# Layer 1's output stage as a pipeline of single tiles, and a ring of twenty end rows in layer 1's pass

## The diff under test

In `edge_phase` the ring `ends` has four slots of `per` steps each: one step for layer 0, as before, and five for layer 1. There a store takes the rows of five steps at once, and ScalarE waits for a slot's store only at the first of its five steps. `layer1_output_phase` is written anew: each engine has a loop over slots `s`, in which it works on tiles `s + 1` to `s - 4` by kind of operation. The statistics, the square root, the reciprocal and the normalisation are made tile by tile, a result is stored as soon as it is there, the factors have four buffers in place of two, and TensorE reads the one-hot types where they lie, without GpSimd's copies. `counts` stays as it is, once for five tiles.

```diff
--- before.py
+++ after.py
 HOTA = 3
 METAR = 4
 METAR1 = 6
-ENDR = 4
+ENDS_GROUP = (1, 5)
+ENDS_SLOTS = 4
 SUMS = 3
...
         ring = METAR if layer == 0 else METAR1
+        per, slots = ENDS_GROUP[layer], ENDS_SLOTS
+        ENDR = per * slots
         scale = DK ** -0.5 if layer == 0 else 1.0
         kv = sb("kv", [128, KVRING, 2, KVW], FP)
...
-        ends_stored = [sem(f"ends_stored{u}") for u in range(ENDR)]
+        ends_stored = [sem(f"ends_stored{u}") for u in range(slots)]
...
-                if j is not None:
+                if j is not None and j % per == per - 1:
+                    u = (j // per) % slots
                     sp.wait_ge(ends_ready, j + 1)
-                    sp.dma_start(g.sums[j], ends[P:P + 2, j % ENDR, :]).then_inc(ends_stored[j % ENDR], 16)
-            for u in range(ENDR):
+                    sp.dma_start(g.sums[j - per + 1:j + 1].rearrange("k e w -> e k w"),
+                                 ends[P:P + 2, u * per:(u + 1) * per, :]).then_inc(ends_stored[u], 16)
+            for u in range(slots):
                 sp.wait_ge(ends_stored[u], 16 * (STEPS // ENDR))
             for u in range(2):
                 sp.wait_ge(stat_stored[u], 32 * (NB // 2))
...
-                    if j >= ENDR:
-                        act.wait_ge(ends_stored[j % ENDR], 16 * (j // ENDR))
+                    if j >= ENDR and j % per == 0:
+                        act.wait_ge(ends_stored[(j // per) % slots], 16 * (j // ENDR))
                     nc.scalar.copy(ends[96:PE_ROWS, j % ENDR, :], psA[j % SUMS][96:PE_ROWS, 0:SUMW]).then_inc(ends_ready, 1)
...
+        GB = 4
+        gbs = sb("gbs", [P, GB, 2 * D], FP)
+        stats = sb("stats", [P, 2, 6], FP)
         mv = sb("mv", [P, NU, 2], FP)
...
+        AHEAD = 7
+        SLOTS1 = NT + 4
...
                     sp.dma_start(joint[r, rows, :], jt[r, rows, :]).then_inc(joint_loaded[i], 16)
-            for i in range(NIT):
-                sp.wait_ge(result_ready, i * NU + NU)
+            for a in range(NT):
+                sp.wait_ge(result_ready, a + 1)
                 for r in ROWS:
-                    sp.dma_start(outt[r, bass.ds(i * NU, NU), :], z[r, :, :]).then_inc(stored, 16)
-            sp.wait_ge(stored, 32 * NIT)
+                    sp.dma_start(outt[r, a:a + 1, :], z[r, a % NU:a % NU + 1, :]).then_inc(stored[a % NU], 16)
+            for u in range(NU):
+                sp.wait_ge(stored[u], 32 * NIT)
...
         @block.gpsimd
         def _(pool):
+            def join(a):
+                if a < NU:
+                    pool.wait_ge(joint_first[a], 32)
+                elif a % NU == 0:
+                    pool.wait_ge(joint_loaded[a // NU], 32)
+                nc.gpsimd.tensor_tensor(g.acc[:, a, 0:SUMW], g.acc[:, a, 0:SUMW], joint[:, a, :], ALU.add) \
+                    .then_inc(joint_added, 1)
+            def scale(a):
+                pool.wait_ge(norm_ready, a + 1)
+                pool.wait_ge(gb_moved, a + 1)
+                if a >= NU:
+                    pool.wait_ge(stored[a % NU], 32 * (a // NU))
+                nc.gpsimd.tensor_tensor(z[:, a % NU, :], norm[:, a % NU, :], gbs[:, a % GB, 0:D], ALU.mult) \
+                    .then_inc(scaled, 1)
+                pool.wait_ge(scaled, a + 1)
+                nc.gpsimd.tensor_tensor(z[:, a % NU, :], z[:, a % NU, :], gbs[:, a % GB, D:2 * D], ALU.add) \
+                    .then_inc(z_ready, 1)
+            for a in range(AHEAD):
+                join(a)
+            for s in range(SLOTS1):
+                if is_tile(s + AHEAD):
+                    join(s + AHEAD)
+                if is_tile(s - 3):
+                    scale(s - 3)
         @block.scalar
         def _(act):
+            def aggregate(a):
+                if a % NU == 0:
+                    act.wait_ge(counts_ready, a // NU + 1)
+                if a >= NU:
+                    act.wait_ge(aggT_in_psum, a - NU + 1)
+                nc.scalar.activation(agg[:, a % NU, :], g.acc[:, a, 0:D], ACT.Copy, scale=rn[:, a:a + 1]).then_inc(agg_ready, 1)
+            def keep_part(a):
+                if a % NU == 0:
+                    act.wait_ge(node_loaded[a // NU], 64)
+                if a >= NU:
+                    act.wait_ge(y_ready, a - NU + 1)
+                nc.scalar.activation(hk[:, a % NU, :], g.Hn[:, a, :], ACT.Copy, scale=keep[:, a:a + 1]).then_inc(hk_ready, 1)
+            def move_factors(a):
+                act.wait_ge(gb_in_psum, a + 1)
+                if a >= GB:
+                    act.wait_ge(z_ready, a - GB + 1)
+                nc.scalar.copy(gbs[:, a % GB, :], psG[a % 2][0:P, :]).then_inc(gb_moved, 1)
+            def deviation(a):
+                act.wait_ge(var_ready, a + 1)
+                if a >= NU:
+                    act.wait_ge(rstd_ready, a - NU + 1)
+                nc.scalar.activation(std[:, a % NU:a % NU + 1], mv[:, a % NU, 1:2], ACT.Sqrt, bias=g.eps[0:P, :]) \
+                    .then_inc(std_ready, 1)
             act.wait_ge(loaded, 16 * 15)
             nc.scalar.activation(gate, gate, ACT.Exp, scale=-1.0).then_inc(skip_exp, 1)
+            aggregate(0)
             act.wait_ge(scalars_ready, 1)
+            keep_part(0)
+            for s in range(SLOTS1):
+                if is_tile(s + 1):
+                    aggregate(s + 1)
+                    keep_part(s + 1)
+                if is_tile(s - 2):
+                    move_factors(s - 2)
+                    deviation(s - 2)
         @block.tensor
         def _(pe):
+            def turn_input(a):
+                pe.wait_ge(agg_ready, a + 1)
+                if a >= 2:
+                    pe.wait_ge(am_ready, a - 1)
+                for c in range(KC):
+                    ins = nc.tensor.transpose(psT[a % 2][:, c * P:(c + 1) * P], agg[:, a % NU, c * 128:(c + 1) * 128],
+                                              g.eye(P))
+                ins.then_inc(aggT_in_psum, 1)
+            def norm_factors(a):
+                if a >= 2:
+                    pe.wait_ge(gb_moved, a - 1)
+                nc.tensor.matmul(psG[a % 2][0:P, :], ty.hot[:, a * P:(a + 1) * P], parts[:, D:3 * D],
+                                 start=True, stop=True).then_inc(gb_in_psum, 1)
+            def transform(a):
+                if a >= 2:
+                    pe.wait_ge(y_ready, a - 1)
+                nc.tensor.matmul(psO[a % 2][0:P, 0:D], ty.hot[:, a * P:(a + 1) * P], parts[:, 0:D],
+                                 start=True, stop=False)
+                pe.wait_ge(am_ready, a + 1)
+                for n in range(NTY):
+                    for c in range(KC):
+                        ins = nc.tensor.matmul(psO[a % 2][0:P, 0:D], am[:, a % NU, n, c * P:(c + 1) * P], Wt[:, c, n, :],
+                                               start=False, stop=(n == NTY - 1 and c == KC - 1))
+                ins.then_inc(out_in_psum, 1)
             pe.wait_ge(gate_ready, 1)
             for k in range(NT):
                 ins = nc.tensor.matmul(psA[0:P, k:k + 1], ty.hot[:, k * P:(k + 1) * P], parts[:, 3 * D:VW],
                                        start=True, stop=True)
             ins.then_inc(alpha_in_psum, 1)
+            for s in range(SLOTS1):
+                if is_tile(s):
+                    turn_input(s)
+                if is_tile(s - 1):
+                    if s == 1:
+                        pe.wait_ge(w_loaded, 16 * NTY)
+                    norm_factors(s - 1)
+                    transform(s - 1)
         @block.vector
         def _(dve):
...
+            def mask(a):
+                dve.wait_ge(aggT_in_psum, a + 1)
+                if a >= NU:
+                    dve.wait_ge(out_in_psum, a - NU + 1)
+                types = ty.row[:, a * P:(a + 1) * P].unsqueeze(1).to_broadcast([128, KC, P])
                 for n in range(NTY):
+                    ins = nc.vector.scalar_tensor_tensor(am[:, a % NU, n, :].rearrange("p (c n) -> p c n", c=KC), types,
                                                          float(n),
+                                                         psT[a % 2][:, 0:KC * P].rearrange("p (c n) -> p c n", c=KC),
                                                          ALU.is_equal, ALU.mult)
                 ins.then_inc(am_ready, 1)
+            def output(a):
+                dve.wait_ge(out_in_psum, a + 1)
+                dve.wait_ge(hk_ready, a + 1)
+                if a >= NU:
+                    dve.wait_ge(norm_ready, a - NU + 1)
+                nc.vector.scalar_tensor_tensor(y[:, a % NU, :], psO[a % 2][0:P, 0:D], alpha[:, a:a + 1], hk[:, a % NU, :],
+                                               ALU.mult, ALU.add).then_inc(y_ready, 1)
+            def moments(a):
+                dve.wait_ge(y_ready, a + 1)
+                nc.vector.bn_stats(stats[:, a % 2, :], y[:, a % NU, :]).then_inc(stats_ready, 1)
+            def variance(a):
+                dve.wait_ge(stats_ready, a + 1)
```

(154 more changed lines are left out.)

4 lines of the change are left out of this document (removed).

## The computation

```python
x = x + gnn0(relu(layernorm(x)))          # layer 0
h = relu(layernorm(x))
# layer 1: edges have one of 6 types, nodes one of 3
att  = (q[dst] * key[type, src]).sum(-1) * rel_pri / sqrt(dk)
w    = softmax of att over the edges with the same (dst, type)
t    = (segment_sum(w * val[type, src], (dst, type)) summed over types) / max(number of types present, 1)
alpha  = sigmoid(skip)[node_type]
trans  = t @ Wa[node_type] + ba[node_type]
out    = trans * alpha + h * (1 - alpha)
normed = layernorm(out) * ln_g[node_type] + ln_b[node_type]
x      = x + where(has_msg, normed, h)    # the output, 3125 x 256, float32
```

## Where the time went without the edit

| | before |
|---|---|
| median of 3 runs | 2255.96 us (2254.72 to 2263.26) |
| the profiled execution's own time | 2263.4 us |
| its span | 2261.6 us |
| busy: TensorE / VectorE / ScalarE / GpSimd | 1614.8 / 1725.6 / 1240.1 / 1394.6 us |
| layer 1's pass: first and last copy of end rows | 1469.6 us, 2059.3 us |
| last stage: first mask, last result | 2118.05 us, 2254.99 us |

### Profiler output for the unedited kernel

How to read it: one execution, slowest core, us unless ns; L and a number is a source line. 1 busy time by engine, 2 the same in 40 slices (tenths; PEclk the granted TensorE clock), 3 DMA queues, 4 the chain that set the end, 5 groups by cost and what they waited for, 6 DMA issues and landing times. The chain is left out here.

```text
span 2261.6 us, 34499 instructions
## 1 busy us (share of the span) xinstructions
PE 1614.8 (71%) x7665; PEld 1007.8 (45%) x7665; DVE 1725.6 (76%) x3844; ACT 1240.1 (55%) x4389; POOL 1394.6 (62%) x1476
## 2 busy tenths in 40 slices
PE   0575777778777777289999993477777767774576
PEld 0343555555555555144444441254554544442454
DVE  4887999999999999465454433688888978886475
ACT  0231577778787788023233220188888979884222
POOL 0245777777777771577777673677777767650344
PEclk9996788999999998579999997589889989997788
DMA  4536999999999994625453434798999898984501
GB/s 112 154 109 182 203 221 200 233 214 201 238 208 209 225 215 76 165 61 151 139 153 89 130 112 141 196 239 233 216 204 198 221 215 231 206 174 97 124 23 35
DMA packets 195150, 381.94 MB, mean 169 GB/s; under 512 B 54749, under 2 KB 112750, under 8 KB 191578
## 3 DMA queue, kind: packets, MB, share of 16 engines
q0 software_dynamic: 83936, 233.00, 45.1%
q1 hardware_dynamic: 107096, 142.90, 24.3%
q10 hardware_dynamic: 3924, 3.84, 0.8%
HBM read 311.73 MB, written 68.67 MB: 168 GB/s over the span
## 5 line engine op out<-in xcount | busy, mean ns | idle before, releaser
L1212 POOL DMA_INDIRECT g_kv<-kv,idx x880 | 872.9, 992 | 359.9 <-issue 241.9
L1274 ACT ACTIVATE g_kv<-g_kv,g_W 128x64 f32<-128x64 f32 x3408 | 864.5, 334 | 111.6 <-DVE g_W L1499 101.8
L1366 PE MATMUL g_psA<-g_kv,g_hota 128*127 128x257 f32 x1760 | 516.5, 420 | 89.5 <-ACT g_kv L1274 41.4
L1325 PE MATMUL g_psQ<-Qs,g_hot 125*128 x2640 | 421.3, 300 | 145.0 <-DVE g_kv L1421 109.9
L145 POOL DMA_INDIRECT moved<-word_cols,to_cols x392 | 391.0, 998 | 140.2 <-issue 132.7
L1366 PEld LDWEIGHTS g_psA<-g_kv,g_hota 128*127 128x127 f32 x1760 | 326.9, 207 | 169.1 <-DVE g_hota L1438 91.1
L1325 PEld LDWEIGHTS g_psQ<-Qs,g_hot 125*128 125x128 bf16 x2640 | 248.9, 104 | 274.3 <-issue 212.5
L1421 DVE TENSOR_TENSOR g_kv<-g_kv,g_psQ 128x512 f32<-128x512 f32 x440 | 298.6, 679 | 33.7 <-DMA g_kv<-kv,idx 30.8
L1426 DVE TENSOR_REDUCE g_S<-g_kv 128x8 f32<-128x512 f32 x440 | 298.5, 678 | 1.1
L1447 DVE TENSOR_TENSOR acc<-acc,g_psA 127x257 f32 x440 | 182.3, 414 | 74.9 <-ACT g_ends L1293 64.0
L2027 PE MATMUL t_psM<-n_W,t_hm 128*125 128x384 f32 x600 | 235.0, 516 | 0.0
(11 more groups left out here) (341 smaller groups left out, 1742.3 us busy)
## 6 DMA issues: line engine op xcount, KB each, us to landing
g_meta<-meta SPq DMA_DIRECT2D x330, 128.0 KB
kv<-acc SPq DMA_DIRECT2D x13, 1344.0 KB
kv<-Qs SPq DMA_DIRECT2D x12, 1344.0 KB
g_kv<-kv,idx POOLq DMA_INDIRECT x880
sums<-g_ends SPq DMA_DIRECT2D x440, 2.0 KB
moved<-word_cols,to_cols POOLq DMA_INDIRECT x392
kv<-p_qkv SPq DMA_DIRECT2D x25, 224.0 KB
joint<-y_zero SPq DMA_DIRECT2D x1, 2810.9 KB
```

The costliest lines, as they stand in the source:

```text
L1212: nc.gpsimd.indirect_dma_start(out=kv[:, j % KVRING, f, 0:2 * D], out_offset=None, in_=table[0:rows_in, :], in_offset=bass.IndirectOffsetO ...
L1274: ins = nc.scalar.activation(rows, rows, ACT.Copy, scale=W[:, (j // G) % 2, f, h, j % G:j % G + 1])
L1325: ins = nc.tensor.matmul(psQ[j % 2][:, f * D:(f + 1) * D], hot[0:P, (j // 2) % HOTP, j % 2, f * 128:f * 128 + 128], Q2[:, bass.ds(t * (3 * ...
L1366: ins = nc.tensor.matmul(psA[j % SUMS][0:PE_ROWS, 0:SUMW], hota[:, j % HOTA, f, :], kv[:, j % KVRING, f, D:D + SUMW], start=(f == 0), stop ...
```

## On the chip

Faster: a run takes 2.7% less time than it did.

| | before | after |
|---|---|---|
| median of 3 runs | 2255.96 us | 2196.63 us (2195.59 to 2201.36) |
| ratio | | 0.9734, 95% interval 0.9695 to 0.9772 |
| span of the profiled execution | 2261.6 us | 2199.3 us (its own time 2201.4 us) |

The spans differ by 62.3 us, and four marks of the two traces divide this. Layer 1's last copy of end rows starts at 2041.7 in place of 2062.0: 20.3 us. (The table ahead gives 2059.3 us for it before; the trace has three more copies, the last of them at 2062.04.) From there to the last stage's first load it is 44.1 in place of 45.4 us: 1.3 us. From that load to the last result it is 109.6 (2085.8 to 2195.4) in place of 148.1 us (2107.4 to 2255.5): 38.5 us.

What follows compares the result with a forecast made beforehand. It took gathers, ScalarE and VectorE as near full in layer 1's pass, and VectorE as the new last stage's limit. From 2256 us, 13 us for the pass and 22 us for the stage gave 2221 us, range 2206 to 2242.

Steps and rivals of the forecast that it cites:

- both mechanisms: Layer 1's pass and last stage: twenty slots remove ScalarE's 34.6 us of store waits; spreading group-edge work makes VectorE the limit.
- 4.2 us a tile: Last stage: VectorE's 3.7 us, plus 0.18 us for a reciprocal and some 0.3 us of handovers, per tile.
- only 22 us shorter: Last stage, first transposed tile to last result: 116 us against 137.8, so 22 us less.
- 13 us for the pass over the graph's edges: Layer 1's pass: of 34.6 us of ScalarE's store waits removed, about 13 us reach the end; other waits fill part.
- 0.3 us for handovers: Last stage: an estimate of some 0.3 us of handovers added to each tile's VectorE time.
- First output about 4 us earlier: Last stage: first output comes about 4 us earlier, as no four transposes and no group boundary stand before it.
- Fill and drain, 11 us: Last stage: about 11 us of fill and drain beside 105 us for 25 tiles, giving 116 us.
- TensorE's clock: Last stage before the change: TensorE busy 100.8 us at mean granted clock 0.85; half clock named as a risk.
- The way in which the forecast had the change fail: Last stage: finer handovers, TensorE at half clock and GpSimd stretching VectorE make a tile 6.5 us; chance of slower 0.03.
- The 2270 us named for that case: Whole kernel if tiles last 6.5 us: 25 tiles take 163 us, kernel 2270 us, even with the pass 13 us shorter.
- ScalarE's 34.6 us of waits for stores: Layer 1's pass: 18 waits for stores of end rows, expected to go with twenty slots.
- fifteen: Layer 1's ring: with twenty slots a store has fifteen more steps to land.

## Afterwards

### Why the prediction was too cautious

The direction and both mechanisms held: a deeper ring freed ScalarE of its waits for stores, and with a group's last steps spread over the tiles VectorE became the limit. The forecast was 35 us less, the result 59, and the step that failed is a term of the sum: 4.2 us a tile for VectorE in the new last stage, where 3.65 us were measured. It made the stage only 22 us shorter. A second term was too small as well, 13 us for the pass over the graph's edges, where 20 were measured. With the tile put right alone the forecast would be 2208 us; it takes both to come near 2197.

**The main cause of the gain is the last stage: 41 of the 62 us by which the spans differ.** From its first load to the end of the program it took 154.2 us before and 113.5 us after; with the stage changed alone the kernel took 38.5 us less (ratio 0.9826). What went away is the edge between groups of five tiles. Inside a group the old stage was already as fast as the new pipeline: outputs came 3.46 us apart before and 3.45 us after. But the first output past an edge came 8.97, 10.34, 10.44 and 7.67 us after the last one. From first to last output of 25 tiles it took 111.2 us before and takes 87.6 us now: 23.6 us. The end after the last output gives 11.0 us more, an earlier first output 3.9, and the last store 2.2.

**The price of a tile (4.2 us, forecast; 3.65 us, measured).** The forecast took VectorE's 92.6 busy us, divided by 25 (3.7), and added 0.18 us for a reciprocal of each tile and 0.3 us for handovers, which came from no row of a trace. The first part held (91.9 busy us now); both additions were wrong.

- The handovers cost nothing. VectorE has no idle time before its operations in steady state; what it waits for is there, as other work lies between an operation and the one that made its input. With a third of TensorE's products left out, outputs stayed 3.45 us apart and the stage took 113.8 us in place of 113.5: VectorE's chain of operations is the pace.
- Busy time before wasn't all work. VectorE's groups in the last stage, before (first two lines) and after (last two), mean ns after the comma:

```profile
L2609 DVE SCALAR_TENSOR_TENSOR Qs<-Qs,f_has,f_hx 125x256 f32<-125x256 f32 x25 | 18.6, 743 | 8.3 <-POOL Qs L2439 8.3
L2618 DVE SCALAR_TENSOR_TENSOR f_hx<-Hn,f_alone,X 125x256 f32<-125x256 f32 x25 | 17.7, 710 | 2.6 <-DVE Qs L2609 0.5
```

```profile
L2606 DVE SCALAR_TENSOR_TENSOR Qs<-Qs,f_has,f_hx 125x256 f32<-125x256 f32 x25 | 21.2, 847 | 0.5 <-POOL Qs L2438 0.5
...
L2599 DVE SCALAR_TENSOR_TENSOR f_hx<-Hn,f_alone,X 125x256 f32<-125x256 f32 x25 | 11.3, 453 | 0.0
```

The residual (`f_hx`) took 710 ns on average before and 453 ns after, with the same operands: 6.4 us less. The operation that writes the result (`Qs<-Qs,f_has,f_hx`) went the other way, from 743 to 847 ns: 2.6 us more. The 3.8 us between them outweigh the reciprocals, which take 3.6 us in place of 0.9. That is why 20 more instructions came without more busy time. (The counts, 3 us longer, are made up for by neighbouring operations that overlap by 3 us more.) What differs for the two operations is what GpSimd does beside them. Before, the residual started in the middle of its multiplication; in the new order it starts ahead of it (2115.85 against 2115.93 us in the trace of the kernel after), and the result's operation falls into it instead:

```profile
2157.81 0.79 POOL L2437 TENSOR_TENSOR Qs<-Qs 125x256 f32<-125x256 f32 x1 [3.49 <-ACT Qs L2487]
...
2158.13 0.75 DVE L2618 SCALAR_TENSOR_TENSOR f_hx<-Hn,f_alone,X 125x256 f32<-125x256 f32 x1
```

So the new stage still holds stretched time. The result's operation takes 0.86 us in steady state, and the last one, with GpSimd done, 0.48:

```profile
2193.55 0.86 DVE L2606 SCALAR_TENSOR_TENSOR Qs<-Qs,f_has,f_hx 125x256 f32<-125x256 f32 x1
2194.93 0.48 DVE L2606 SCALAR_TENSOR_TENSOR Qs<-Qs,f_has,f_hx 125x256 f32<-125x256 f32 x1 [0.53 <-POOL Qs L2438]
```

Little of these 0.38 us a tile could be won by a change on VectorE alone, as TensorE is busy for 3.46 us a tile too. In the old order the residual even lasted 2.38 us while GpSimd ran five additions without a gap:

```profile
2141.01 3.19 POOL L2420 TENSOR_TENSOR acc<-acc,f_joint 125x257 f32<-125x257 f32 x5
...
2142.11 2.38 DVE L2618 SCALAR_TENSOR_TENSOR f_hx<-Hn,f_alone,X 125x256 f32<-125x256 f32 x1
...
2144.41 0.74 DVE L2641 BATCH_NORM_STATS2 f_stats<-Qs 125x6 f32<-125x256 f32 x2
```

It ends after the additions have ended (2141.01 + 3.19 = 2144.20). At the next two edges another operation lasted 2.34 and 2.44 us in the same way. With GpSimd's copies left out of the old stage, the additions of the first edge ran far earlier, and the residual there took 0.48 us; the three edges got 1.9, 1.4 and 1.4 us shorter. But in that kernel an operation also took only 0.68 us in the middle of five such additions, so VectorE can get in between two of them. The Trainium skill, "SBUF — State Buffer", section "SBUF: two separate sides", says that VectorE's operations with two SBUF inputs and GpSimd's share a pair of ports by an exclusive lock, held for the whole of an instruction; the 2.38 us beside 0.45 us for the same operation alone agree with a lock. Why VectorE waited for all the remaining additions in one case and for a single one in the other stays open.

24 steps of 4.2 us are 100.8 us, and 87.6 were measured: 13 of the 19 us by which the forecast for the stage and the program's end fell short. Of the rest, 2 us lie ahead of the first mask and 2 us in the last store.

**First output about 4 us earlier: right, its reason in part.** It came 20.4 us after the stage's first load before (2107.4 to 2127.8), and 16.5 us after it now (2085.8 to 2102.3). The reason given, four tiles' transposes and a group's boundary less ahead of it, holds for 2.3 us from first mask to first output; 1.6 us lie ahead of the first mask.

**Fill and drain, 11 us: nearly right.** It is 7.5 us from first mask to first output and 5.5 us from the last output to the last result. From the last output to the last result it took 16.5 us before, since a whole group's statistics and scaling followed it: 11.0 us saved there alone. The forecast left out the last store, which is 2.2 us quicker with one tile in it.

**TensorE's clock: in the mean only.** At three of the old edges TensorE was idle 5.9 to 7.3 us, and the next tile's 12 passes then took 4.4 to 4.5 us in place of 2.85. The granted clock was 0.64 in the first of these stretches, so a good part of it ran at the lower of the two levels (1.2 and not 2.4 GHz). With spare matmuls that filled these gaps of the old stage the passes took 2.85 us at a granted clock of 1.00, and the stage 147.5 us in place of 154.5 to 154.8; the whole kernel took 3.9 us less (ratio 0.9977, 0.9959 to 0.9995). About 7 of the 41 us are the clock's by these traces. The other 34 us are, in the main, VectorE's and GpSimd's work that stood in series at the edges and at the end, some 5 us of it three operations stretched beside additions, and the 2.2 us of the last store. The Trainium skill, "TensorE: Matmul & The Clock Gate", section "HAM oscillation — how this bites in real kernels", warns of idle gaps of TensorE between bursts for this reason; both traces agree, with 4.43 us after a gap of 5.87 us and 2.85 us where it was filled. The way in which the forecast had the change fail, 6.5 us a tile for all tiles, mistook a cost of the old edges for one of the new pipeline. There only the first tile's passes were slow (5.42 us at a granted clock of 0.52), and from 2110.1 to 2190.4 us the granted clock was 1.00. The 2270 us named for that case also left out the 11 us of fill and drain; with them its sum is 2279 us.

**GpSimd's copies of one-hot types** were not in the forecast's sum, and they add nothing clear of noise: with them alone left out, the kernel took 0.9993 of the time before (0.9974 to 1.0012). The shorter edges then were mostly paid back by slower passes after them (5.22 in place of 4.43 us at the first).

**The pass: 13 us forecast, 20 us measured on the same chip.** ScalarE's 34.6 us of waits for stores went, as forecast. (A slot's store had four steps to land and now has sixteen, twelve more and not fifteen, as five steps are stored together.) How much of it reaches the end was a guess. The gathers then waited 28.6 us for buffers and not 47.5, 18.9 us less. On three chips the fall of this wait (18.9, 14.3 and 19.9 us) lay within 2 us of what the pass gained (19.9, 12.5 and 20.1 us), which speaks for the gathers as what the old ring of four held up; no run changed the gathers alone. The gain differed between the chips: with the ring alone, on a second chip on which ScalarE waited about 16 us for stores, the kernel took only 8.7 us less (ratio 0.9964), and by the traces of that chip the pass got 12.5 us shorter. A ring of twenty with a store for each step did as well (0.9953), so the depth counts and not the number of stores. Why ScalarE waited longer for its stores on one chip than on another wasn't found.

### What to carry to other kernels

Where a stage works in groups with a series of small steps at each group's end, price the edge with all that hangs on it: the series, the engine that falls to a lower clock and is slow on the next tile, and the drain of a whole group at the end. Here tiles inside a group were as fast as the pipeline's, and the intervals of one recurring instruction (3.46 us inside a group, 8.97 and 10.4 across an edge, 6.46 after it) showed the gain before any model: 24 steps at the pace inside a group are 83 us, nearer to the 87.6 measured than the sum of busy times plus a guess at handovers. That was partly luck, as the old pace was TensorE's and the new one is VectorE's, and the two happened to be equal. And busy time of VectorE beside GpSimd isn't all its work: the shortest duration of an operation is its floor, the mean is what the old order made of it, and a new order can stretch another operation in its place.

### What the runs showed of the hardware

- A VectorE operation with two SBUF operands, 0.45 us alone, took 2.38 us beside five GpSimd additions without a gap between them (3.19 us). It started 1.1 us into them and ended only after the last; waiting for one of them, about 0.64 us each on average, would have been much shorter. With the additions out of its way it took 0.48 us. It is no rule: in the kernel without GpSimd's copies of one-hot types, a VectorE operation of the same shape that fell into five additions (3.56 us) ended 0.3 us after the one it had met, 0.68 us in all. And beside two GpSimd operations with 0.07 us between them, the second waiting for the first, a VectorE operation ended 0.2 us into the second (0.86 us in all).
- 12 passes of 256 columns took 4.43 us (granted clock 0.64) after 5.87 us in which TensorE was idle, and 2.85 us (granted clock 1.00) where matmuls whose result isn't used filled the gap. These cost less than they brought: the kernel took 0.9977 of the time (0.9959 to 0.9995).
- A wait of one semaphore between two operations of one engine, with the result ready, left no idle time on VectorE: with 20 more instructions from first mask to last result it was busy 91.9 us in place of 92.6, and of 9.3 us without work 5.1 lay before the first output and 1.5 before the second.
